# FP4 feed-forward: rounding by a masked power of two, and a batch's second half interleaved with the next batch

## The edit

Rounding is done on VectorE alone. The scaled value's exponent bits are masked out, which leaves its power of two; this is raised to at least 1, multiplied by 1.5 * 2^22, added to the scaled value and subtracted again, so that the addition rounds to the step of that power. The two passes of ScalarE and the comparisons are gone. The inverse scale is multiplied by 1 - 2^-23 first. The inner values are quantized in two halves of 1408 (four tiles each), and the normalizing and quantizing of the next batch's x stands between the multiplications of the second half and its quantizing. The loop over the batches is written out on each engine. On TensorE the down projection of a second half comes after the first four gate and up tiles of the next batch, and the output is added to x between the two halves of the next batch.

```diff
@@ -34,6 +34,7 @@
+EXPONENT, LIFT, TOWARDS_ZERO = 0x7F800000, 1.5 * 2.0 ** 22, 1.0 - 2.0 ** -23
@@ -340,42 +341,28 @@
...
         self.scale, self.inverse = k.sb("scale", [P, n]), k.sb("inverse", [P, n])
-        self.scaled, self.size = k.sb("scaled", [P, widest]), k.sb("size", [P, widest])
-        self.sign = k.sb("sign", [P, widest], BF16)
-        self.low, self.high = k.sb("low", [P, widest], BF16), k.sb("high", [P, widest], BF16)
-
-    def scale_down(self, link, src, width, scaled_ready):
+        self.scaled, self.binade, self.lifted = k.sb("scaled", [P, widest]), k.sb("binade", [P, widest]), k.sb("lifted", [P, widest])
+        self.level = k.sb("level", [P, widest], BF16)
+
+    def quantize(self, link, dst, src, width):
+
+
 
         v, n = self.nc.vector, width // FP4_BLOCK
         blocks = lambda ap: ap.rearrange("p (n c) -> p n c", c=FP4_BLOCK)
-        link(v.tensor_reduce(self.scale[:, 0:n], blocks(src), AX.X, ALU.max, apply_absolute_value=True))
-        link(v.tensor_scalar(self.scale[:, 0:n], self.scale[:, 0:n], 1.0 / 6.0, 1e-12, ALU.mult, ALU.max))
-        link(v.reciprocal(self.inverse[:, 0:n], self.scale[:, 0:n]))
-        v.tensor_tensor(blocks(self.scaled[:, 0:width]), blocks(src), along(self.inverse[:, 0:n], FP4_BLOCK),
-                        ALU.mult).then_inc(scaled_ready, 1)
-
-    def split(self, width, split_ready):
-
-        self.nc.scalar.activation(self.size[:, 0:width], self.scaled[:, 0:width], ACT.Abs).then_inc(split_ready, 1)
-        self.nc.scalar.activation(self.sign[:, 0:width], self.scaled[:, 0:width], ACT.Sign).then_inc(split_ready, 1)
-
-    def round(self, link, dst, width, split_ready, b):
-
-
-        v, n = self.nc.vector, width // FP4_BLOCK
-        size, low, high = self.size[:, 0:width], self.low[:, 0:width], self.high[:, 0:width]
-        link.eng.wait_ge(split_ready, 2 * b + 1)
-        link(v.tensor_scalar(high, size, 5.0, 2.0, ALU.is_gt, ALU.mult))
-        link(v.scalar_tensor_tensor(high, size, 3.5, high, ALU.is_gt, ALU.add))
-        link(v.tensor_scalar(low, size, 0.25, None, ALU.is_gt))
-        link(v.scalar_tensor_tensor(high, size, 2.5, high, ALU.is_gt, ALU.add))
-        link(v.scalar_tensor_tensor(low, high, 2.0, low, ALU.mult, ALU.add))
-        for middle_point in (0.75, 1.25, 1.75):
-            link(v.scalar_tensor_tensor(low, size, middle_point, low, ALU.is_gt, ALU.add))
-        link.eng.wait_ge(split_ready, 2 * b + 2)
-        link(v.scalar_tensor_tensor(low, low, 0.5, self.sign[:, 0:width], ALU.mult, ALU.mult))
-        blocks = lambda ap: ap.rearrange("p (n c) -> p n c", c=FP4_BLOCK)
-        return v.tensor_tensor(blocks(dst), blocks(low), along(self.scale[:, 0:n], FP4_BLOCK), ALU.mult)
+        scale, inverse = self.scale[:, 0:n], self.inverse[:, 0:n]
+        scaled, binade, lifted, level = (t[:, 0:width] for t in (self.scaled, self.binade, self.lifted, self.level))
+        link(v.tensor_reduce(scale, blocks(src), AX.X, ALU.max, apply_absolute_value=True))
+        link(v.tensor_scalar(scale, scale, 1.0 / 6.0, 1e-12, ALU.mult, ALU.max))
+        link(v.reciprocal(inverse, scale))
+        link(v.tensor_scalar(inverse, inverse, TOWARDS_ZERO, None, ALU.mult))
+        link(v.tensor_tensor(blocks(scaled), blocks(src), along(inverse, FP4_BLOCK), ALU.mult))
+        bits = lambda ap: ap.bitcast(mybir.dt.int32)
+        link(v.tensor_scalar(bits(binade), bits(scaled), EXPONENT, None, ALU.bitwise_and))
+        link(v.tensor_scalar(binade, binade, 1.0, LIFT, ALU.max, ALU.mult))
+        link(v.tensor_tensor(lifted, scaled, binade, ALU.add))
+        link(v.tensor_tensor(level, lifted, binade, ALU.subtract))
+        return v.tensor_tensor(blocks(dst), blocks(level), along(scale, FP4_BLOCK), ALU.mult)
 
 
 CHUNKS = [(0, 128), (128, 128), (256, 96)]
...
@@ -410,13 +397,10 @@
...
-            fp4.scale_down(link, raw[:], width, scaled_ready)
-            fp4.round(link, quantized[:], width, split_ready, 0).then_inc(quantized_ready, 1)
+            fp4.quantize(link, quantized[:], raw[:], width).then_inc(quantized_ready, 1)
...
-            act.wait_ge(scaled_ready, 1)
-            fp4.split(width, split_ready)
...
@@ -458,10 +441,14 @@
...
 
+    HALF = J // 2
+    WIDE = HALF * FF4
+    gate_bank = lambda j: (2 + 2 * (j % 2)) * BANK
...
         def _(pool):
-            with pool.Fori(0, B) as b:
+            for b in range(B):
...
@@ -474,101 +461,122 @@
                 norm.vector(dve, link, b, x)
                 norm.xn, norm.xn_ready = xq, xq_ready
                 dve.wait_ge(xn_ready, b + 1)
-                fp4.scale_down(link, xn[:], J * D, xscaled)
-                fp4.round(link, xq[:], J * D, xsplit, b).then_inc(xq_ready, 1)
-
-            quantize_x(0)
-            def body(b, ahead):
-                link.restart()
-                for j in range(J):
-                    up = ps[:, (3 + 2 * (j % 2)) * BANK:(3 + 2 * (j % 2)) * BANK + FF4]
+                fp4.quantize(link, xq[:], xn[:], J * D).then_inc(xq_ready, 1)
+                dve.wait_ge(xq_ready, b + 1)
+
+            def multiply(b, h):
+                for j in range(h * HALF, (h + 1) * HALF):
                     dve.wait_ge(gate_ready, b * J + j + 1)
-                    v.tensor_tensor(hidden[:, j * FF4:(j + 1) * FF4], gate[:, j % 2, :], up, ALU.mult).then_inc(hidden_ready, 1)
-                dve.wait_ge(hidden_ready, b * J + J)
-                fp4.scale_down(link, hidden[:], J * FF4, hscaled)
-                fp4.round(link, hq[:], J * FF4, hsplit, b).then_inc(hq_ready, 1)
-                dve.wait_ge(hq_ready, b + 1)
-                if ahead:
-                    quantize_x(b + 1)
+                    v.tensor_tensor(hidden[:, j * FF4:(j + 1) * FF4], gate[:, j % 2, :],
+                                    ps[:, gate_bank(j) + BANK:gate_bank(j) + BANK + FF4], ALU.mult).then_inc(hidden_ready, 1)
+
+            def quantize_hidden(b, h):
+                at = slice(h * WIDE, (h + 1) * WIDE)
+                dve.wait_ge(hidden_ready, b * J + (h + 1) * HALF)
+                if b:
+                    dve.wait_ge(hT_in_psum, (b - 1) * J + (h + 1) * HALF)
+                fp4.quantize(link, hq[:, at], hidden[:, at], WIDE).then_inc(hq_ready, 1)
+                dve.wait_ge(hq_ready, 2 * b + h + 1)
+
+            def add_out(b):
                 dve.wait_ge(out_in_psum, b + 1)
                 v.tensor_tensor(rows_of(x, b), rows_of(x, b), op, ALU.add).then_inc(x_updated, 1)
 
-            with dve.Fori(0, B - 1) as b:
-                body(b, True)
-            body(B - 1, False)
+            quantize_x(0)
+            for b in range(B):
+                multiply(b, 0)
+                quantize_hidden(b, 0)
+                if b:
+                    add_out(b - 1)
+                multiply(b, 1)
+                if b + 1 < B:
+                    quantize_x(b + 1)
+                quantize_hidden(b, 1)
+            add_out(B - 1)
 
         @block.scalar
         def _(act):
-            def split_x(b):
-                act.wait_ge(xscaled, b + 1)
-                fp4.split(J * D, xsplit)
+            def bring_x(b):
                 act.wait_ge(norm.xT_in_psum, b + 1)
                 act.wait_ge(hidden_ready, b * J)
                 for h in range(2):
                     last = nc.scalar.copy(norm.xT[:, h * BANK:(h + 1) * BANK], norm.ps[:, h * BANK:(h + 1) * BANK])
                 last.then_inc(norm.xT_ready, 1)
 
-            split_x(0)
-            def body(b, ahead):
-                for j in range(J):
+            def open_gates(b, h):
+                for j in range(h * HALF, (h + 1) * HALF):
                     act.wait_ge(gate_in_psum, b * J + j + 1)
-                    if j >= 2:
+                    if b * J + j >= 2:
                         act.wait_ge(hidden_ready, b * J + j - 1)
-                    nc.scalar.activation(gate[:, j % 2, :], ps[:, (2 + 2 * (j % 2)) * BANK:(2 + 2 * (j % 2)) * BANK + FF4],
-                                         ACT.Silu).then_inc(gate_ready, 1)
-                act.wait_ge(hscaled, b + 1)
-                fp4.split(J * FF4, hsplit)
-                for j in range(J):
+                    nc.scalar.activation(gate[:, j % 2, :], ps[:, gate_bank(j):gate_bank(j) + FF4], ACT.Silu).then_inc(gate_ready, 1)
+
+            def bring_hidden(b, h):
+                for j in range(h * HALF, (h + 1) * HALF):
                     act.wait_ge(hT_in_psum, b * J + j + 1)
                     at = (6 + j % 2) * BANK
                     nc.scalar.copy(hqT[:, j % 2, 0:2 * P], ps[:, at:at + 2 * P])
                     nc.scalar.copy(hqT[0:96, j % 2, 2 * P:3 * P], ps[0:96, at + 2 * P:at + 3 * P]).then_inc(hT_ready, 1)
-                if ahead:
-                    split_x(b + 1)
-
-            with act.Fori(0, B - 1) as b:
-                body(b, True)
-            body(B - 1, False)
+
+            bring_x(0)
+            for b in range(B):
+                open_gates(b, 0)
+                if b:
+                    bring_hidden(b - 1, 1)
```

(86 more changed lines are left out.)

## The computation

```python
BLOCK = 16
_GRID = [0.0, 0.5, 1.0, 1.5, 2.0, 3.0, 4.0, 6.0]
_MID = [0.25, 0.75, 1.25, 1.75, 2.5, 3.5, 5.0]

def fp4_quant_dequant(x):            # along the last dim
    xb = x.reshape(shape[:-1] + (shape[-1] // BLOCK, BLOCK))
    scale = jnp.max(jnp.abs(xb), axis=-1, keepdims=True) / 6.0
    scale = jnp.maximum(scale, 1e-12)
    xn = xb / scale
    idx = jnp.searchsorted(_MID, jnp.abs(xn))
    return (_GRID[idx] * jnp.sign(xn) * scale).reshape(shape)

def fp4_linear(x, w):
    return einsum('bsk,nk->bsn', fp4_quant_dequant(x), fp4_quant_dequant(w))

# x (4, 1024, 128), w_gate and w_up (352, 128), w_down (128, 352)
h = silu(fp4_linear(x, w_gate)) * fp4_linear(x, w_up)
out = fp4_linear(h, w_down)
```

## Baseline

| | before |
|---|---|
| median of 3 runs | 5018.09 us (5012.36 to 5028.45) |
| the profiled execution | 5012.55 us, span 5010.8 us |
| mean granted TensorE clock | 0.718 |
| VectorE (DVE) busy | 3393.2 us (68%), 7605 instructions |
| TensorE (PE) busy | 3079.3 us (61%), 15053 instructions |
| ScalarE (ACT) busy | 2330.2 us (47%), 5582 instructions |
| GpSimd (POOL) busy | 1565.8 us (31%), 3722 instructions |

### Profiler output for the unedited kernel

The page is one execution under the profiler, slowest core; times in us unless marked ns, Lnnn a source line. Parts: engine busy times, 40 slices in busy tenths (PEclk is TensorE's granted clock), DMA queues, the critical chain, the costliest instruction groups (busy, mean ns, idle before and its releaser), DMA issues. The chain is left out here.

```text
span 5010.8 us, 56218 instructions
## 1 busy us (share of the span) xinstructions
PE 3079.3 (61%) x15053; PEld 1563.1 (31%) x15053; DVE 3393.2 (68%) x7605; ACT 2330.2 (47%) x5582; POOL 1565.8 (31%) x3722
## 2 busy tenths in 40 slices
PE   3523366666633243566666666666766938999869
PEld 1322222222222132233333333343343223444322
DVE  4677687978977766677777777777762256666522
ACT  1112143433422112777777877777761212555622
POOL 0000043734620000666666666566650000000000
PEclk8666688888876665666666666666665566999965
DMA  1000000000000001000000000000000022222000
GB/s 42 0 0 0 13 0 0 0 0 0 0 0 0 0 23 29 15 15 15 16 17 14 17 17 14 16 15 17 15 5 22 2 66 34 30 33 36 11 2 17
DMA packets 61249, 71.16 MB, mean 14 GB/s; under 512 B 30378, under 2 KB 33708, under 8 KB 60652
## 3 DMA queue, kind: packets, MB, share of 16 engines
q1 hardware_dynamic: 60880, 67.32, 6.2%
HBM read 52.05 MB, written 14.68 MB: 13 GB/s over the span
## 5 line engine op out<-in xcount | busy, mean ns | idle before, releaser
L1933 ACT ACTIVATE unused<-score,point 128x256 uint8<-128x256 f32 (+7 forms) x1152 | 680.6, 593 | 24.0 <-POOL point L1658 23.7
L1944 ACT ACTIVATE pT<-banks 128x512 f32<-128x512 f32 (+3 forms) x768 | 364.9, 477 | 365.0 <-PE banks L1739 364.5
L127 POOL TENSOR_TENSOR rstd<-vare,minus_half 128x8 f32<-128x8 f32 x38 | 62.3, 1639 | 1411.1 <-DVE vare L119 1411.1
L737 POOL TENSOR_TENSOR gain<-du,b_now 128x1024 f32<-128x1024 f32 x128 | 413.1, 3247 | 214.8 <-DVE state L790 133.6
L889 PE MATMUL banks<-seen,ident 128*128 128x512 f32 x512 | 304.3, 726 | 214.3 <-DVE seen L796 214.3
L1802 DVE TENSOR_SCALAR_CACHE_REDUCE score<-banks 128x256 f32<-128x256 f32 (+3 forms) x992 | 424.9, 450 | 16.0 <-PE banks L1709 15.2
L1670 POOL TENSOR_TENSOR below<-score,pen 128x256 f32<-128x256 f32 (+7 forms) x512 | 421.0, 845 | 36.9 <-DVE pen L1832 25.0
L790 DVE TENSOR_TENSOR_SCAN state<-decay,gain 128x1024 f32<-128x1024 f32 x128 | 407.0, 3218 | 24.5 <-POOL gain L737 12.0
L1422 DVE TENSOR_REDUCE best<-banks 128x1 f32<-128x512 f32 (+3 forms) x512 | 289.5, 587 | 192.3 <-PE banks L1327 95.8
L1443 ACT ACTIVATE pT<-banks 128x256 f32<-128x256 f32 (+7 forms) x512 | 325.1, 651 | 194.6 <-PE banks L1352 118.4
L1736 PE MATMUL banks<-qh,kh 86*128 86x512 bf16 (+3 forms) x768 | 323.9, 423 | 141.4 <-ACT rows L1953 102.5
(11 more groups left out here) (327 smaller groups left out, 6930.3 us busy)
## 6 DMA issues: line engine op xcount, KB each, us to landing
qh<-q_parts SPq DMA_DIRECT2D x576, 16.0 KB
kh<-k_parts SPq DMA_DIRECT2D x576, 16.0 KB
qh<-q_parts SPq DMA_DIRECT2D x144, 64.0 KB
kh<-k_parts SPq DMA_DIRECT2D x144, 64.0 KB
q_parts<-qs SPq DMA_DIRECT2D x8, 768.0 KB, 3.8
k_parts<-ks SPq DMA_DIRECT2D x4, 768.0 KB, 3.7
pair_sums<-sums_now SPq DMA_DIRECT2D x64, 36.0 KB, 1.5
sums<-pair_sums SPq DMA_DIRECT2D x1, 2304.0 KB, 9.6
```

Source lines behind the costliest of these rows:

```text
L737: nc.gpsimd.tensor_tensor(gain[:, c, :], du[:, c, :], b_now[:, slot, :], ALU.mult).then_inc(gain_ready, 1)
L1933: last = nc.scalar.activation(unused[:, at], score[i % BUFFERS][:, at], ACT.Sign, bias=bias[:, r:r + 1], accum_out=signs[:, i % CLASSES, r ...
L1944: nc.scalar.activation(pT[:, pT_at[u]:pT_at[u] + q1 - q0], slot(t)[:, 0:q1 - q0], ACT.Exp, scale=1.0 / SHRINK).then_inc(tile_read, 1)
```

## On the chip

The edit saved 4.0% of the run time.

The kernel after took 4817.59 us (median of 4 runs, 4809.87 to 4826.69) against 5016.38 us before (5012.36 to 5028.45): ratio 0.9601, 95% interval 0.9577 to 0.9624. That is 199 us less, where 245 had been forecast; the time lies 6 us above the stated range.

What follows compares the result with a forecast made beforehand. VectorE was taken to bound both FP4 stages. Per stage 94 us from rounding, 20 from interleaving and 5 from the tail, twice, plus 7 for the weights, made about 245 us: 5018 falls to 4773 us, range 4742 to 4812.

Steps and rivals of the forecast that it cites:

- the terms of the rounding: FP4 stages, VectorE: quantizing inner values falls 16.4 us and x 7.2 us per batch, 94 us per stage.
- the saving on the weights: Quantizing of the weights at the start: the new rounding saves 7 us, once.
- the 16 us named as a risk: FP4 quantizing: 16 us of the saving are lost if the integer mask runs as a full pass.
- the interleaving: FP4 gate waits: early tiles computed under quantizing leave 4 to 8 us per batch, saving 20 us per stage.
- shorter tail: End of each FP4 stage: only half of the last down projection trails, saving about 5 us per stage.
- a chain of TensorE, ScalarE and VectorE: Third and fourth tile of each half pass these engines in turn, so 4 to 8 us of waits remain per batch.
- The counterforce named beforehand: Dense last stages: TensorE's clock falls from 0.9 to 0.6, costing some 375 us, for 5150 us; slower was given 0.01.

## Afterwards

### Why the prediction was right in direction and too large in size

4773 us had been forecast, 4742 to 4812 as the range; the kernel took 4817.6 us, 199 us less than before instead of 245.

**The main cause.** The new rounding is the gain. Put alone into the kernel before, in its old order, it gives 4807.8 us (ratio 0.9587, 0.9571 to 0.9603), no slower than the whole change with 4817.6 us (0.9601, 0.9577 to 0.9624). The new order alone, with the old rounding, gives 5020.0 us (1.0014, 1.0003 to 1.0025). VectorE bounds the FP4 stages, and a quantizing of 2816 values fell there from 38.8 us to 22.7 in two halves (20.9 in one go), that of x from 15.9 to 8.8.

**Right: the terms of the rounding.** The forecast added up five full passes of 1.62 us and two scalar passes of 0.9 us per half (a scalar pass combines one tensor with a constant), with small operations 11.3 us; a half took 11.4. It put x at 8.7, measured 8.8, and the saving on the weights at 7, measured 8. The integer mask costs 894 ns at 1408 values, as much as a floating-point scalar pass, so the 16 us named as a risk for it weren't lost. These terms made 2 x 94 + 7 = 195 us of the 245, and they came: put alone, quantizing all 2816 values in one go, the rounding took 105 and 102 us off the two stages and 8 off the weights.

**The step that failed: the interleaving, put at 20 us per stage of saved waits and 5 us of shorter tail.** The step whose size was wrong is the first of the two. The tail was nearly right: the wait for the last down projection fell from 11.8 to 7.5 us in the first stage. VectorE's waits for gates fell in that stage only from 47.6 to 40.2 us, 7 us instead of 20. The prediction put what is left at 4 to 8 us per batch; it is 8.6 to 9.4 us in the three batches behind the first and 40.2 / 4 = 10 with the cold start. It counted the third and fourth tile of a half as a chain of TensorE, ScalarE and VectorE, and gave no price to the clock at which TensorE would run them.

In each half the first two tiles are ready, but TensorE has to stand still before it may begin the third: 3.7 and 7.0 us in one batch, 4.5 to 7.0 in the next two. It then runs the third and fourth tile at half its clock (granted 0.50, 1.2 GHz of 2.4), where gate and up of a tile take about 2.4 us instead of 1.2. Before, the eight tiles of a batch were one run, slow at its start and then at the full clock, with waits of 0.66 and 0.85 us. From the kernel before, first batch:

```profile
302.37 1.38 PE L543 MATMUL banks<-wgateT,xT 128*128 128x352 f32 x2
...
304.23 0.76 PE L543 MATMUL banks<-wgateT,xT 128*128 128x352 f32 x2
...
306.11 0.52 DVE L486 TENSOR_TENSOR hidden<-gate,banks 128x352 f32<-128x352 f32 x1 [0.66 <-ACT gate L517]
...
307.48 0.52 DVE L486 TENSOR_TENSOR hidden<-gate,banks 128x352 f32<-128x352 f32 x1 [0.85 <-ACT gate L517]
```

Now VectorE waits twice per batch for two tiles that start behind such a gap, and both times they start slow. Multiplications of zeros that keep TensorE busy in those gaps, and nothing else, brought the wait for the third tile from 2.87 to 1.61 us in most halves, and what is left of the waits to 4.6 to 5.3 us in the three batches behind the first, inside the 4 to 8 forecast. Both stages became 13.1 us shorter, and the kernel went from 4817.6 us (4810.2 in its repeat) to 4780.4. The waits for gates of the first stage were then 27.5 us, 20 less than before, which is the term forecast, and the two stages 119 and 117 us shorter than before, where 94 + 20 + 5 = 119 had been forecast. The zeros were not tried in the old order, whose first tiles also run at half the clock, so how much they would bring there is open. The Trainium skill, "TensorE: Matmul & The Clock Gate", section "Loop structure matters more than you think", says that the loop nest decides whether matmuls keep the fast clock; the runs agree.

**A cost that the sum held without naming it.** Two halves cost 1.8 us per batch more than one whole: 22.7 against 20.9 us, 7 us per stage. The sum had it inside the rounding, as 22.6 us; set against the interleaving, where it belongs, it takes back nearly all that the order saves. With the new rounding alone the first stage had 45.0 us of waits for gates and a tail of 10.6 us; the order brought these to 40.2 and 7.5, 8 us less, and paid 7 for the halves. What the order is worth is 230.1 - 228.7 = 1.4 us in one stage and 1.6 in the other.

**Not foreseen: later stages took longer.** The FP4 stages and the weights saved 218 us, but the traces end only 196 us apart; the sum had put the other stages at no change. Top-k attention, whose code is unchanged, took 2067.7 us in both traces of after and 2055.3, 2059.0 and 2059.7 in three of kernels with the old feed-forward (the last two on another chip). VectorE's idle time at a branch on a value that it reads into a register, 64 times, grew by 9 us: 2.94 us each instead of 2.80. The four traces of kernels whose feed-forward is written out have 186.0 to 188.4 us there, the four with the loop 178.8 to 182.3; the new rounding with the loop lies between in the length of the stage, at 2064.1 us. But with six operations added ahead of the quantizing of the weights, and nothing else, that idle time grew by 2.6 us and the stage by 0.7, so it isn't shown that the 9 us make the stage longer. The cause stays open; that it is the place of the code is a guess that no run isolates. In causal attention and at the end, two executions of the same kernel differ by several us (834.2 and 828.6 us; 182.0 and 185.9).

**The counterforce named beforehand**, a lower clock in the dense last stages, granted 0.9 before, didn't come. Those slices lie in causal attention: its granted clock was 0.86 as a whole before, and 0.85 and 0.86 in two traces of after. Its price was also too high: only four slices of 125 us were granted 0.9, not six, so 0.6 there would have cost 250 us and not 375. The last low-rank stage was at 0.56 before and 0.55 after.

In sum: of the 245 forecast, the interleaving with its halves already paid for in the rounding brought 218 - 195 = 23 instead of 50, which leaves 218; about 20 given back in the later stages leave the 199 measured. Either miss alone, 27 or 20 us on 4773, would have left the time inside the range of 4742 to 4812 us.

### What to carry to other kernels

Where a quantizing or another elementwise chain bounds a stage, count full passes and scalar passes of VectorE: replacing comparisons with middle points by a mask, an addition and a subtraction took ten full passes down to five, and the sum by rows held within 1 us. Interleaving to fill waits has to be charged with its own price: the fixed costs of more and shorter instructions, and TensorE's clock, when one long burst becomes short ones behind idle time; look at the slow rows at the start of each burst and price the new bursts by those, not by the middle. And compare the stages that didn't change as well, in two traces of each kernel, before reading a small loss there.

### What the runs showed of the hardware that was not expected

- TensorE, at its full clock in its last rows (0.76 us), was at half of it when it went on after 4.5, 4.7 and 7.0 us of standing still (1.54 us). Zeros multiplied into unused PSUM columns are enough to hold it up: a row of 0.76 us again. With them TensorE was busy for 137.9 us of the first stage instead of 111.4, at a granted clock of 0.79 instead of 0.69, and the stage became 13.1 us shorter.
- A bitwise mask on int32 runs as fast as a float32 operation with a constant: 894 ns at 1408 values both.
- Reading a value into a register and branching on it left VectorE idle for 2.8 to 2.9 us, 64 times, and that moved by 0.14 us each between the kernel before and the one after, though the change is in another stage. The Trainium skill, "Runtime: NRT & Kernel Launch", section "Instruction fetch mechanics", says that a taken branch out of the instructions at hand forces a fetch before execution goes on; no run here shows that this is what moved.
